# Identity matmuls into an unused PSUM bank ahead of the last two layernorm transposes of each stage

**Profiler page.** The page is one execution under the profiler, slowest core; times in us unless marked ns, Lnnn a source line. Parts: engine busy times, 40 slices in busy tenths (PEclk is TensorE's granted clock), DMA queues, the critical chain, the costliest instruction groups (busy, mean ns, idle before and its releaser), DMA issues.

```text
span 3917.5 us, 38661 instructions
## 1 busy us (share of the span) xinstructions
PE 3252.3 (83%) x13680; PEld 1357.6 (35%) x13680; DVE 2481.7 (63%) x3473; ACT 1499.4 (38%) x2567; POOL 1086.6 (28%) x784
## 2 busy tenths in 40 slices
PE   0997897788978977889789778897987777998998
PEld 0442232234422322344223223442232233444544
DVE  7646549966465489754564797554647984554654
ACT  0343534323435354224262542252625422433523
POOL 5010007840100068501101485102014861001010
PEclk6997998898989988989899899897998997989989
DMA  4220001122200011132000110310001103022020
GB/s 131 77 69 10 1 1 43 43 71 83 70 10 1 1 43 43 59 94 70 10 1 1 44 43 27 127 70 9 1 1 44 43 16 104 13 66 74 7 62 12
DMA packets 140958, 166.07 MB, mean 42 GB/s; under 512 B 50141, under 2 KB 100057, under 8 KB 140633
## 3 DMA queue, kind: packets, MB, share of 16 engines
q1 hardware_dynamic: 140761, 163.48, 13.0%
HBM read 109.82 MB, written 11.27 MB: 31 GB/s over the span
## 4 chain that ended last, share of the span: by engine, by line
PE 58%; DVE 22%; issue 7%; ACT 5%; DMA 4%; POOL 2%; SPq 2%; DVEq 0%; ACTq 0%; POOLq 0%; another core or an unknown queue 0%
PE banks L570 8%; PE banks L616 7%; DVE banks L1424 7%; PE banks L599 5%; PE banks L1266 5%; DVE row_max L663 5%; PE banks L1070 4%; PE banks L1204 4%; PE banks L913 3%; PE banks L767 3%; DMA arena<-in_wo 3%; DVE arena L1433 2%; PE banks L1060 2%; PE banks L1118 2%; DVE arena L1424 2%
## 5 line engine op out<-in xcount | busy, mean ns | idle before, releaser
L663 DVE TENSOR_REDUCE row_max<-banks 128x1 f32<-128x512 f32 (+3 forms) x1216 | 761.6, 658 | 245.0 <-PE banks L573 151.0
L728 ACT ACTIVATE arena<-banks 128x512 f32<-128x512 f32 (+1 forms) x1216 | 659.1, 578 | 585.4 <-PE banks L602 354.1
L1266 PE MATMUL banks<-arena,ident 128*128 128x512 f32 x1024 | 547.2, 674 | 182.8 <-POOL arena L1350 107.5
L388 POOL TENSOR_SCALAR ln_rstd<-ln_mean_var 128x1 f32<-128x1 f32 x112 | 42.6, 381 | 2131.7 <-DVE ln_mean_var L344 2131.4
L570 PE MATMUL banks<-arena 128*128 128x512 bf16 (+4 forms) x1536 | 533.4, 372 | 111.2 <-DVE arena L968 38.3
L1364 POOL TENSOR_TENSOR arena<-arena 128x1024 f32<-128x1024 f32 x172 | 404.5, 2363 | 377.6 <-DMA arena<-state_rows 285.2
L1335 ACT ACTIVATE banks<-arena,A 128x511 f32<-128x511 f32 x512 | 331.8, 681 | 443.6 <-DVE banks L1424 299.0
L599 PE MATMUL banks<-arena 128*128 128x512 bf16 (+4 forms) x1536 | 469.7, 336 | 14.4 <-ACT arena L728 12.3
L1266 PEld LDWEIGHTS banks<-arena,ident 128*128 128x128 f32 x1024 | 209.6, 214 | 513.9 <-issue 217.4
L570 PEld LDWEIGHTS banks<-arena 96*128 96x128 bf16 (+1 forms) x1536 | 155.8, 102 | 501.1 <-DVE row_max L663 356.9
L616 PE MATMUL banks<-arena 128*32 128x512 f32 (+3 forms) x3072 | 327.3, 498 | 1.3
(11 more groups left out here) (185 smaller groups left out, 4294.3 us busy)
## 6 DMA issues: line engine op xcount, KB each, us to landing
arena<-arena SPq DMA_DIRECT2D x312, 128.0 KB
arena<-state_rows SPq DMA_DIRECT2D x64, 512.0 KB, 5.2
arena<-in_W_inT SPq DMA_DIRECT2D x8, 2048.0 KB, 11.6
arena<-in_W_outT SPq DMA_DIRECT2D x4, 2048.0 KB, 11.1
arena<-in_x SPq DMA_DIRECT2D x4, 1024.0 KB, 6.1
arena<-in_wq SPq DMA_DIRECT2D x4, 1024.0 KB, 5.6
arena<-in_wk SPq DMA_DIRECT2D x4, 1024.0 KB, 7.9
arena<-in_wv SPq DMA_DIRECT2D x4, 1024.0 KB, 10.1
```

The costliest lines, as they stand in the source:

```text
L663: dve.tensor_reduce(m.mx[:, hg % 2, v:v + tile.heads], m.bank[:, u % 2, tile.all()].rearrange("p (g n) -> p g n", g=tile.heads), AX.X, ALU ...
L728: act.activation(a.probs[:, i % SLOTS, tile.all()], m.bank[:, 2 + i % 3, tile.all()], ACT.Exp, scale=a.scale).then_inc(a.exped, 1)
L1266: mm = pe.matmul(m.bank[:, 6, :], m.ident[:, :], m.prod(u)[:, x, :], start=False, stop=(k == 3 and x == 1))
```

**Starting point.**

| | before |
|---|---|
| median of three runs | 3920.22 us (3909.81 to 3923.31) |
| profiled execution, own time | 3919.22 us |
| its span | 3917.5 us |
| granted TensorE clock, mean | 0.903 of full speed |
| TensorE matmul busy | 3252.3 us, 83% |
| VectorE busy | 2481.7 us, 63% |
| ScalarE busy | 1499.4 us, 38% |
| share of the chain that ended last: PE, DVE | 58%, 22% |
| transposes of the layernorms (L400) | 101.3 us busy in 576 instructions, 162.8 us idle before them |

**Computes.**

```python
x = x + _L0_attn_a_ref(_layernorm(x), wq, wk, wv, wo)       # causal attention, rope, 32 heads
x = x + _L0_ffn_ref(_layernorm(x), U1, V1, U2, V2, b1, b2)  # low-rank gated FFN
x = x + _L0_attn_b_ref(_layernorm(x), Wq_d, ..., Wo, bo)    # latent attention
x = x + _L0_ffn_ref(_layernorm(x), U1, V1, U2, V2, b1, b2)
x = x + _L1_attn_a_ref(_layernorm(x), W_in, ..., W_out)     # state-space scan
x = x + _L1_ffn_ref(_layernorm(x), codes, absmax, bias)     # NF4 linear
x = x + _L1_attn_b_ref(_layernorm(x), Wq, Wkv, Wo, bo)      # grouped attention
x = x + _L1_ffn_ref(_layernorm(x), codes, absmax, bias)
```

**Change tried.** A function `idle` multiplies the 128x128 f32 identity by itself eight times, into four column blocks of a bank that nothing else uses at that point, twice over. It is called ahead of each of the last two `ln_turn` calls of the attention output, the latent output, the FFN, the first NF4 linear and the scan output. That makes 28 places of two calls each: six sublayer ends for each of four batches in the first pass, and one for each batch in the second. The calls wait for nothing and no one waits for them; their results are not read.

```diff
+def idle(pe, m, bank):
+    for _ in range(2):
+        for c in range(NC):
+            pe.matmul(m.bank[:, bank, c * P:(c + 1) * P], m.ident[:, :], m.ident[:, :], start=True, stop=True)
+
@@ output_tensor (the same in latent_output_tensor)
     for t in range(NT - 2, NT):
+        idle(pe, m, 4)
         ln_turn(pe, m, s, a.i + 1, t)
@@ feed_tensor
     for t in range(NT - 2, NT):
+        idle(pe, m, 2)
         ln_turn(pe, m, s, f.i + 1, t)
@@ nf4_tensor
     if i == LN_N1:
         for t in range(NT - 2, NT):
+            idle(pe, m, 5)
             ln_turn(pe, m, s, i + 1, t)
@@ scan_tensor
     for t in range(NT - 2, NT):
+        idle(pe, m, 0)
         ln_turn(pe, m, s, LN_S + 1, t)
```

**Effect.** Faster: a run takes 0.57% less time than it did.

| | before | after |
|---|---|---|
| median, nine runs each | 3914.78 us | 3891.08 us |
| ratio to before, 95% interval | 1 | 0.9943 (0.993 to 0.9956) |
| span of the profiled execution | 3917.5 us | 3888.2 us |
| granted TensorE clock, mean | 0.903 | 0.921 |
| layernorm transposes, busy | 101.3 us | 89.9 us |

The change made the kernel 23.7 us faster, 0.57%. The forecast was 10 us. One of the nine executions after the change took 5729.02 us at a mean granted clock of 0.716, in a slower state of the chip, and the ratio leaves it out; the other eight took 3887.51 to 3897.94 us.

What follows compares the result with a forecast made beforehand. The path at each sublayer end was taken to run through tile 3, its transposes, the copy to xT and the next sublayer's first matmuls. 29 us added and 40 us removed gave 10 us faster: 3910 us, between 3885 and 3940.

Steps and rivals of the forecast that it cites:

- The clock falls at sublayer ends, and the next sublayer pays: After the thin transposes, the next sublayer often starts at the lower clock: eight instructions 6.53 us against 3.70 us.
- The price, 29 us: Tile 3 transposed 0.8 us late at 16 places and 1.3 us late at 12: 29 us added, all on the path.
- The sum: Over all sublayer ends: 29 us added, 40 us removed, so 10 us faster, 3910 us.
- The gain, 44 us at most and 40 counted on: Clock given back at sublayer starts and last transposes: upper bound about 44 us if TensorE stays busy through both waits.
- the four microseconds taken off for safety: In the clock gain over all sublayer ends: some 40 us counted on, of an upper bound of about 44 us.
- the FFN starts: First matmuls of the eight FFNs: 45.1 us, where 3.70 us each would be 29.6 us; gain 15 us.
- The latent starts: First eight instructions of the latent sublayer: 2.8 us gained in each of four batches, 11 us.
- The scan's start: Start of the scan, at 0.68 of full clock over 6 us: 1.9 us gained each, 8 us in four batches.
- cold last transposes and the values' start: Last transposes at sublayer ends run at low clock, and the values' start: may give another 10 us.
- The strongest way to the other side: Behind FFN and latent attention, calls cost nearly 3.5 us at fallen clock, keeping back 20 us: about 3950 us; no separate chance.

**Why the prediction was right, and where a size was off.**

The main cause: the added matmuls keep TensorE busy while it would wait for the normalised tiles, the granted clock stays at its upper level into the next sublayer, and this is worth more than the time by which the calls push the last tile back. With the calls' matmuls shrunk to one column by one, in the same number and places, the kernel took 3913.17 us, against 3911.17 us without them; with full matmuls it took 3891.08 us, against 3914.78 us. The range of 3885 to 3940 us held the result, and the direction was right, but the forecast of 10 us was less than half of the 23.7 us measured.

1. **The clock falls at sublayer ends, and the next sublayer pays.** Right. The prediction read it from a latent start of 6.53 us against 3.70 us for eight instructions at full clock. Measured on that start, the granted clock was 0.55 before and 1.00 after, and the time fell to 3.60 us. This agrees with the Trainium skill, "TensorE: Matmul & The Clock Gate", Part 1, that "the default state is throttled, and activity releases the throttle". Speaking of the warm-up at a kernel's start, the same part puts the ramp's penalty below 1% of a typical kernel's span; here the clock had fallen again at 22 of the 28 sublayer ends, and holding it up with half the matmuls per call gave 1.2% (ratio 0.9884), so for this kernel the measurement decides.

2. **The price, 29 us.** Right in size. The sum took one call at 1.75 us, and tile 3 as 0.8 us late after attention, scan and NF4 and 1.3 us late after FFN and latent attention, which makes 28.4 us. A call took 1.95 us. Take the boundary between two sublayers as the stretch from the addition of the last tile to a fixed early matmul of the next sublayer. Where the clock had been up anyway, this stretch grew by 0.93 us (6.93 to 7.86 us behind the scan). Behind the first FFN it is 10.45 us with both calls and 9.36 us with the first one alone, 1.09 us. That is 16 x 0.93 + 12 x 1.09 = 28 us. Over all 28 boundaries the difference between both calls and the first alone is 28.4 us (19.0 against 47.4 us gained). Not all of it reached the end: the spans of these two kernels differ by 23.1 us. With twice the matmuls in each call the kernel took 3995.51 us, 104 us more than the change, and its boundaries were 98 us longer, for 56 x 1.79 = 100 us of added matmul time. So matmuls that don't fit into a wait are on the path nearly in full.

3. **The gain, 44 us at most and 40 counted on.** This is the mis-sized term. At the boundaries it was about 47 us: with the first call alone, whose price is nothing where the clock had been up before (6.93 us behind the scan with it and without), they were 47.4 us shorter, and the kernel's median was 44.9 us shorter. Both lie above the bound of 44 us. No part of the clock stayed lost at the openings of the FFN and latent sublayers, so the four microseconds taken off for safety were not due. Within it, the FFN starts were right (15 us; 45.1 to 29.5 us). The latent starts were put too high (11 us; 23.0 to 14.4 us), because the first batch's 6.53 us was taken for all four, and the others took 5.61, 5.66 and 5.18 us. The scan's start was put at 8 us, and its matmuls took 9.5 us less. What had been a round 10 us for cold last transposes and the values' start was about 14 us: the values' start fell by 5.2 us, the NF4 matmuls, which the sum had left out, by 3.6 us, and the rest is transposes, whose busy time fell by 11.4 us in all.

4. **The sum.** 47 less 28 is 19 us, and 19.0 us is what the boundaries show. The medians differ by 23.7 us and the traced executions by 29.3 us. Of the 10.3 us between 19.0 and 29.3 us, 5.6 us are where the two traced executions lie in their samples: the one before, at 3919.22 us, was 4.4 us above its median, and the one after, at 3889.94 us, 1.1 us below. The other 4.7 us lie outside the boundaries, and their cause is open. The boundaries themselves differ between executions: with tiny matmuls, where the clock fell as before, they were 6.3 us shorter in the trace and the median was 2.0 us longer. So the gain read from one pair of traces is an estimate, good to some 6 us. With the first call alone the boundaries (47.4 us) account for the median's whole gain (44.9 us).

5. **The strongest way to the other side**, a clock already low when the calls start, so that each costs twice, didn't come about: 54 of the 56 calls took 1.95 us, the full-clock price, and the other two 1.99 and 2.15 us. Where a call did start low, behind the first batch's first FFN in the kernel with the first call alone, it took 2.33 us and the clock was back for the next sublayer. The prediction's own figure for this case was also too mild: it added 2 us for each place, where two calls at twice 1.75 us add 3.5 us.

So the change bought 47 us for 28 us. Nearly all of the price could be left out: with half the matmuls per call the kernel took 3866.24 us, and with the first call alone 3866.31 us, both with the FFN starts at 29.5 us.

**What to carry to other kernels.**

Where a chain over other engines leaves TensorE waiting just before a block of matmuls, read the granted clock over that block, not only the wait: here its loss was 47 us over 28 boundaries, and matmuls that fit into the waits held it off at a price of nearly nothing. Fill waits with work that fits into them, since what goes beyond the wait was paid nearly in full here (98 of 100 us), and size it by dropping calls until the clock of the block begins to fall. Count each boundary by its own rows and don't take one batch's for all: here three of four boundaries behind the scan had lost nothing and paid 0.93 us each.

**What was not expected of the hardware.**

- A call of 1.06 us that left 0.84 us of wait in front of tile 2 still empty held the clock as well as one of 1.95 us that left none: behind the second batch's attention the FFN's start took 3.70 us with either and 5.93 us with none, and all FFN starts 29.5 us with either and 45.1 us with none.
- The call ahead of tile 3 wasn't needed: at the same place, with 0.64 us of idle before its transposes and 0.69 us before the next matmuls, these took 3.70 us, the full-clock time.
- Sixteen instructions of one column took 0.54 us and left the clock as it is without them: the FFN starts took 43.0 us, against 45.1 us before and 29.5 us with full ones, and the mean clock was 0.907, where the executions of the kernel before beside it had 0.902 to 0.911.
